# Layer 1's norm sums over all eight chunks in two bf16 parts, one step later; the fold of Wq and Wk by column halves

## What was changed

`HILO`, four bf16 buffers, holds the sums over chunks, of x1 and of its square, each as a high part and a low part. Before, they are taken after chunk 6, and chunk 7 goes into the matmuls as a third operand in bf16 (`cast`). After, chunk 7 is added to the sums in float32 by `stat_chunk(h, 7)`, in the step that `cast` had, then split in two parts; the matmuls come one step later, with two operands for each sum in place of three. `HILO` moves 4096 columns up, to the buffers of chunk 7's mix, and the plain sum of the last two chunks lies where `HILO` was. The fold runs over the first column half for all eight row blocks and then over the second, and a y unit waits for its own column half.

```diff
--- before.py
+++ after.py
@@ -428,9 +428,9 @@
             x_tok[h, e] = dma(SYN, fp(X1 + e * 2048, 1024), xt[e * 128:(e + 1) * 128, h * HT:(h + 1) * HT], x1_sem[e])
 
 
-        acc_tok = {}
+        acc_tok, hl_tok = {}, {}
         sq_free = [None]
-        HILO = [TMP + i * 1024 for i in range(4)]
+        HILO = [TMP + 4096 + i * 1024 for i in range(4)]
 
         def stat_chunk(h, e):
             accx, accq, sq = fp(ACCX, 1024), fp(ACCQ, 1024), fp(SQ, 1024)
@@ -443,17 +443,28 @@
                 return
             t = ACT.did(se.activation(sq, xe, AF.Square))
             DVE.after()
-            DVE.did(ve.tensor_add(accx, fp(X1, 1024) if e == 1 else accx, xe))
+
+            src = fp(X1, 1024) if e == 1 else fp(TMP, 1024) if e == 7 else accx
+            accx = fp(TMP, 1024) if e >= 6 else accx
+            if e == 6:
+                DVE.after(mix_free[0])
+            ta = DVE.did(ve.tensor_add(accx, src, xe))
+            if e == 7:
+                DVE.after(ta)
+                hilo(0, accx)
             DVE.after(t, acc_tok[h])
             sq_free[0] = acc_tok[h] = DVE.did(ve.tensor_add(accq, accq, sq))
-            if e < 6:
-                return
-
-            for i, a in enumerate((accx, accq)):
-                DVE.after(mix_free[0])
-                t = DVE.did(ve.tensor_copy(bf(HILO[2 * i], 1024), a))
-                DVE.after(t)
-                acc_tok[h] = DVE.did(ve.tensor_sub(bf(HILO[2 * i + 1], 1024), a, bf(HILO[2 * i], 1024)))
+            if e == 7:
+                DVE.after(acc_tok[h])
+                acc_tok[h] = hilo(1, accq)
+
+        def hilo(i, a):
+
+            DVE.after(mix_free[1])
+            t = DVE.did(ve.tensor_copy(bf(HILO[2 * i], 1024), a))
+            DVE.after(t)
+            hl_tok[i] = DVE.did(ve.tensor_sub(bf(HILO[2 * i + 1], 1024), a, bf(HILO[2 * i], 1024)))
+            return hl_tok[i]
 
         def down_mix(h, e, kd, k):
             gslot = GG + (e % 2) * 1024
@@ -518,26 +529,15 @@
         def ln1_steps(h, xn_ready):
             XR, XK = XRH[h], XKH[h]
             st = {}
-            xb, sq = bf(SQ, 1024), bf(SQ + 1024, 1024)
             stats = [(fp(ST, 512), fp(ST + 1024, 512)), (fp(SQ, 512), fp(SQ + 1024, 512))]
 
-            def cast():
-                xe = fp(X1 + 7 * 2048, 1024)
-                DVE.after(x1_tok[h, 7], acc_tok[h])
-                st["xb"] = DVE.did(ve.tensor_copy(xb, xe))
-                ACT.after(x1_tok[h, 7], sq_free[0])
-                st["sq"] = ACT.did(se.activation(sq, xe, AF.Square))
-
             def sums():
-                for s in range(2):
-                    c = slice(s * 512, (s + 1) * 512)
-                    hl = [bf(o, 1024)[:, c] for o in HILO]
-                    PE.after(acc_tok[h], st["xb"])
-                    b = bank()
-                    st["mx", s] = (b, mms(ps(b), [(ones[:], r) for r in (hl[0], hl[1], xb[:, c])]))
-                    PE.after(st["sq"])
-                    b = bank()
-                    st["mq", s] = (b, mms(ps(b), [(ones[:], r) for r in (hl[2], hl[3], sq[:, c])]))
+                for i, key in enumerate(("mx", "mq")):
+                    PE.after(hl_tok[i])
+                    for s in range(2):
+                        b = bank()
+                        st[key, s] = (b, mms(ps(b), [(ones[:], bf(HILO[2 * i + k], 1024)[:, s * 512:(s + 1) * 512])
+                                                     for k in range(2)]))
 
             def stat():
                 tok = [None, None]
@@ -570,7 +570,7 @@
                 DVE.after(t, st["rstd"][s], xn_ready)
                 xn1_tok[h, s] = mul(dst, tq, rb)
 
-            steps = [lambda: None, cast, lambda: (sums(), stat())]
+            steps = [lambda: None, lambda: stat_chunk(h, 7), lambda: None, lambda: (sums(), stat())]
             for s in range(2):
                 for q in range(2):
                     steps.append(lambda q=q, s=s: affine(q, s))
@@ -761,15 +761,15 @@
 
 
         PE.after(fold_tok)
-        aq_tok = None
-        for c in range(NC8):
-            for hf in range(2):
+        aq_tok = {}
+        for hf in range(2):
+            for c in range(NC8):
                 b = bank()
                 mm = mms(ps(b), [(S[:, WQ + e * 1024 + c * 128:WQ + e * 1024 + (c + 1) * 128],
                                   S[:, WK + e * 1024 + hf * 512:WK + e * 1024 + (hf + 1) * 512]) for e in range(NC8)])
                 ACT.after(mm, t_free, *go_tok)
-                aq_tok = ACT.did(se.activation(bf(AQK + c * 1024 + hf * 512, 512), ps(b), AF.Identity))
-                bank_free[b] = aq_tok
+                aq_tok[hf] = ACT.did(se.activation(bf(AQK + c * 1024 + hf * 512, 512), ps(b), AF.Identity))
+                bank_free[b] = aq_tok[hf]
         fold_pe = mm
 
         VV, YY = X1, XRK
@@ -792,7 +792,7 @@
             bank_free[b] = v_tok[tt, hf]
 
         def y_unit(e, q):
-            PE.after(aq_tok)
+            PE.after(aq_tok[e // 4])
             b = bank()
             mm = mms(ps(b), [(S[:, AQK + c * 1024 + e * 128:AQK + c * 1024 + (e + 1) * 128], xn_span(q // 2, c, q % 2))
                              for c in range(NC8)])
```

## The computation

```python
def _layernorm(x, axis=-1, eps=1e-5):
    m = jnp.mean(x, axis=axis, keepdims=True)
    v = jnp.var(x, axis=axis, keepdims=True)
    return (x - m) / jnp.sqrt(v + eps)
...
    # layer 1
    xn = _layernorm(x, axis=-1)
    s = _L1_attn_ref(xn, L1_attn_W_qkv)      # softmax(q k^T / 32) v
    g = _silu(_L1_ffn_ref(xn, L1_ffn_W_r, L1_ffn_W_k, L1_ffn_W_v, L1_ffn_mu_r, L1_ffn_mu_k))
    x = x + s * g
```

## Baseline

| what | value |
|---|---|
| median of 3 runs | 1169.31 us (1169.23 to 1169.34) |
| the profiled execution's own time | 1169.7 us |
| its span, slowest core | 1168.7 us (cores: 1166.6 to 1168.7) |
| TensorE (PE) busy | 1142.5 us, 98%, 5284 instructions |
| VectorE (DVE) busy | 510.9 us, 44% |
| ScalarE (ACT) busy | 291.0 us, 25% |
| chain that ended last | PE PS L156 97%, DMA S<-xtok 1% |
| granted TensorE clock by core | 0.997 to 1.0 |

### Its profile

How to read it: one execution, slowest core, us unless ns; L and a number is a source line. 1 busy time by engine, 2 the same in 40 slices (tenths; PEclk the granted TensorE clock), 3 DMA queues, 4 the chain that set the end, 5 groups by cost and what they waited for, 6 DMA issues and landing times.

```text
span 1168.7 us, 15009 instructions; the slowest of 8 cores (1166.6 to 1168.7 us)
## 1 busy us (share of the span) xinstructions
PE 1142.5 (98%) x5284; PEld 525.3 (45%) x5390; DVE 510.9 (44%) x604; ACT 291.0 (25%) x365; POOL 172.2 (15%) x321
## 2 busy tenths in 40 slices
PE   4999999999999999999999999999999999999998
PEld 3444444444444444444444444444444444444444
DVE  4233331555657663225566884011133333433344
ACT  4211111122123111112212733533112233322310
POOL 3222221110111111101011122221000000011121
PEclk8999999999999999999999999999999999999999
DMA  8996677544554765545543579994010122465676
GB/s 203 219 148 101 91 122 185 109 108 103 119 104 73 166 122 79 85 82 104 109 105 57 88 123 153 157 153 118 1 19 19 37 37 45 85 119 115 140 177 169
DMA packets 91402, 126.91 MB, mean 109 GB/s; under 512 B 48192, under 2 KB 48448, under 8 KB 91328
## 3 DMA queue, kind: packets, MB, share of 16 engines
q0 software_dynamic: 35200, 77.61, 40.7%
q1 hardware_dynamic: 56128, 48.33, 15.2%
HBM read 159.47 MB, written 20.97 MB: 154 GB/s over the span
## 4 chain that ended last, share of the span: by engine, by line
PE 97%; DMA 1%; issue 1%; DVE 1%; ACT 0%; SPq 0%; POOL 0%; DVEq 0%; ACTq 0%; POOLq 0%
PE PS L156 97%; DMA S<-xtok 1%; PE PS L293 0%; SPq L127 0%; DVE S L284 0%; DVE BN L243 0%; ACT S L281 0%; DVE BN L244 0%; DVE S L160 0%; ACT S L309 0%; POOL MV L264 0%; DVE S L306 0%; ACT S L771 0%; DVE MV L246 0%; DVE S L889 0%
## 5 line engine op out<-in xcount | busy, mean ns | idle before, releaser
L156 PE MATMUL PS<-S 128*128 128x512 bf16 x5158 | 1128.9, 378 | 7.3 <-ACT S L771 0.9
L156 PEld LDWEIGHTS PS<-S 128*128 128x128 bf16 x5264 | 514.7, 98 | 619.4 <-issue 3.9
L160 DVE TENSOR_TENSOR S<-S,PS 128x512 bf16<-128x512 bf16 x96 | 66.0, 688 | 180.9 <-PE PS L156 172.2
L404 ACT ACTIVATE S<-PS 128x512 bf16<-128x512 f32 x96 | 57.3, 597 | 256.5 <-PE PS L156 190.3
L855 ACT ACTIVATE S<-PS,CB 128x2048 bf16<-128x2048 f32 x16 | 31.5, 1967 | 182.4 <-DVE CB L850 182.4
L848 DVE TENSOR_REDUCE CB<-PS 128x1 f32<-128x1024 f32 x32 | 39.2, 1225 | 72.3 <-PE PS L156 72.3
L127 POOL DMA_DIRECT2D S<-x1s x32 | 17.3, 539 | 338.6 <-DVE S L889 314.5
L127 POOL DMA_DIRECT2D S<-wg x48 | 28.4, 592 | 233.4 <-PE PS L156 230.9
L469 ACT ACTIVATE S<-PS 128x512 bf16<-128x512 f32 x32 | 19.1, 597 | 172.9 <-PE PS L156 172.9
L748 DVE SCALAR_TENSOR_TENSOR S<-S,PS 128x1024 f32<-128x1024 f32 x16 | 19.5, 1221 | 83.9 <-PE PS L156 83.5
L160 DVE TENSOR_TENSOR S<-PS,S 128x512 f32<-128x512 f32 (+1 forms) x33 | 22.3, 676 | 67.2 <-PE PS L156 67.0
(11 more groups left out here) (74 smaller groups left out, 431.2 us busy)
## 6 DMA issues: line engine op xcount, KB each, us to landing
S<-wg POOLq DMA_DIRECT2D x48, 256.0 KB, 4.9
S<-wu POOLq DMA_DIRECT2D x48, 256.0 KB, 5.7
S<-wd POOLq DMA_DIRECT2D x16, 768.0 KB, 7.8
S<-xtok SPq DMA_DIRECT2D x16, 512.0 KB, 10.5
S<-xt SPq DMA_DIRECT2D x16, 512.0 KB, 16.4
x1s<-S SPq DMA_DIRECT2D x16, 512.0 KB, 2.6
S<-x1s POOLq DMA_DIRECT2D x32, 256.0 KB, 5.4
out<-S SPq DMA_DIRECT2D x31, 256.0 KB, 4.8
```

Source lines behind the costliest of these rows:

```text
L156: ins = te.matmul(dst, l, r, start=(i == 0), stop=(i == n - 1))
L160: return DVE.did(ve.tensor_mul(o, a, b))
L404: at = ACT.did(se.activation(sil, ps(bg), AF.Silu, scale=1.0 / 127.0))
```

## Measured

The kernel needs nearly the same time, 0.2% less.

The changed kernel takes 1166.60 us (median of 15 runs, 1166.14 to 1167.34) against 1169.2 us for the kernel before: a ratio of 0.998, 95% interval 0.9972 to 0.9987. The medians are 2.6 us apart, 0.22%; the interval reaches from 1.5 to 3.3 us, so it does not tell whether the gain is over 0.2%. Some executions of several kernels, the one before among them, took 20 to 223 us longer, with the four cores of a die, or all eight, at a mean granted clock of 0.83 to 0.98; they are left out of all comparisons and medians.

The account below looks back on a forecast made before the run. TensorE, busy for 98% of the span, was taken to bound the kernel; 1.7 us for eight matmuls and 0.9 us for the fold's wait sum to 2.6 us less. Forecast 1166.7 us, range 1166.0 to 1168.2 us, 8 times in 10.

Parts of the forecast that it names:

- Eight matmuls less are 1.7 us: Layer 1's two norm sums: each takes 8 matmuls with ones, not 12; 8 x 0.216 = 1.7 us less.
- The fold's last copy no longer holds TensorE: Before the first y unit: the fold's last copy holds TensorE for 0.9 us, and that wait goes whole.
- The eighth chunk's add and split fit ahead of the sums: Second half, VectorE: add and split end near 650.3 us, square sums needed from 651.1 us; 0.6 to 0.8 us to spare.
- The work behind it on VectorE moves later at no cost: VectorE after the split: everything moves 3.5 us later, where it has several microseconds of slack.
- The other side: Second half's split ends late if VectorE's earlier work doesn't move up: TensorE waits 2 to 3 us, time about 1169.5 us.

## Review

### Why the prediction was right

The forecast was 1166.7 us (1166.0 to 1168.2), a drop of 2.6 us; measured were 1166.6 us and a drop of 2.6 us. The main cause: TensorE sets the time throughout (98% busy), and the change takes eight matmuls of 0.216 us and one wait of about 1 us from it, without adding a wait of its own. The norm sums' part alone took 1.6 us off, the fold's part alone 1.1 us. That forecast and median agree to 0.1 us is partly luck: the interval of the gain is 1.5 to 3.3 us, and on a core with full clock the stretch that holds both parts became 3.0 us shorter. The sum lacked 0.16 us of the fold's wait and 0.18 us at the sums.

- **Eight matmuls less are 1.7 us.** Right. With a third operand put back in every sum, and nothing else, the kernel took 1167.8 us, and the stretch of TensorE's work that holds all eight was 1.7 us longer. They count in full because the next work of TensorE was ready each time. Not foreseen was that the old third operand, a copy of chunk 7, came 0.18 us late at the second sums on every core; that went as well. By the Trainium skill, "TensorE: Matmul & The Clock Gate", section "Wait — 56ns, not 53.3ns?", matmuls of 512 columns start 215.7 ns apart at 2.4 GHz; the traces here agree (eight with ones took 1.73 us up to the next unit, 0.216 us each).
- **The fold's last copy no longer holds TensorE.** Right in kind, slightly small in size: the prediction took the idle row, 0.9 us, which leaves out 0.16 us of what the wait costs. The fold's part alone shortened the stretch around it by 1.0 us, and took 1.1 us off the time. What works is only that a y unit waits for the copies of its own column half. With the old loop order and that narrower wait the kernel took 1166.7 us and had no wait at the fold either, because the last copy of the first column half then lies one group of eight matmuls (1.73 us) ahead of the fold's last copy.
- **The eighth chunk's add and split fit ahead of the sums, with 0.6 to 0.8 us to spare.** Right. On a core with full clock the last split ended at 647.42 us and was needed at about 648.0 us. It fits for the two reasons that were given. The sums come one unit (3.46 us) later: with them one step earlier, and nothing else changed, TensorE waited 2.94 us for the split. And the residual add, with which VectorE ends chunk 7 of x1 and on which the chain depends, comes earlier: from the end of the mix's matmuls it is 9.3 us to the end of that add before and 6.8 us after (the mix's end is taken as the sums' start less three units before and four after). The two splits that stood ahead of the mix on VectorE took 4.3 us; 2.5 us of that are won, as forecast, since VectorE now waits 1.4 us for ScalarE and 0.4 us for TensorE there. No run takes this second reason away alone; without the 2.5 us the split would end some 1.9 us too late, an estimate from the same rows.
- **The work behind it on VectorE moves later at no cost.** Right: VectorE is busy for 3.5 us more in all (514.4 against 510.9 us on the slowest cores), and no TensorE wait on it appears after the sums.
- **The other side was priced too low.** The strongest way to be wrong was that the split came late: a wait of 2 to 3 us, 1169.5 us. That did not happen in the changed kernel, but a run with the sums one step earlier shows what such waits cost: there they were 2.94 and 0.70 us, and the time was 1172.0 us, not the 1170.2 us that the waits and the changed kernel's time add up to. Each wait costs 0.16 us more than its row, and on three of eight cores the clock granted to TensorE fell after the longer one (0.69 to 0.73 as the mean of the next 5 us, a mix of the levels of 2.4 and 1.2 GHz), which cost each of them about 2 us. The Trainium skill, same page, section "What's actually happening", gives 1.2 GHz as the level of an idle TensorE, which activity releases; these three cores show a fall after idling, and the five others, after waits of 2.78 to 2.94 us, don't.

The 1.1 us and the 1.6 us are each close to what the timed executions can resolve (intervals of about 2 us in width). That they are two separate effects rests on the traces, where each one is seen alone.

### What to carry to other kernels

Where one engine sets the whole time, moving an operation from it to an engine with idle time gains the time that the operation took of the busy one, if the other engine's chain ends before the busy one needs its result. Write out that chain by its rows, and find the step at which it fits. A wait on "the last of all copies" at a stage's border is worth splitting by what each consumer really reads; here that alone was enough. Waits of 0.7 and 2.9 us let in on TensorE cost 5.4 us, twice what the whole change gave: leave the chain a spare unit rather than a tight one. Look also at where rows of the busy engine fail to overlap: a break of 0.18 us stands in no list of waits.

### What the runs showed of the hardware

- A wait of 2.6 to 2.9 us on TensorE was followed by a lower granted clock on three of eight cores of one execution and not on the others: cores 0, 1 and 7 (waits of 2.94, 2.63 and 2.78 us) lost 1.7 to 2.2 us each; cores 2 to 6 nothing, after waits of 2.78 to 2.94 us. The length of the wait does not tell them apart; what does stays open. No core's clock fell after the waits of 0.7 us in the first half.
- A TensorE wait costs about 0.16 us more than its idle row. The row counts from the modelled end of a matmul, 0.379 us after its start, while the next could have started after 0.216 us. For the fold's wait that gives 0.89 + 0.16 = 1.05 us, and the copy of the first y unit came 1.0 us earlier when the wait was taken out. At an idle row of 0.70 us, four matmuls and the wait took 1.73 us from start to start: 4 x 0.216 + 0.87.
- In the profiled executions of the kernel before and after, TensorE ran at or near full clock on all eight cores at once, 98% busy: mean granted clocks of 0.997 to 1.000, 0.216 us for 512 columns. The same page of the Trainium skill, section "Why this matters for your kernels", says to expect 13/16 of the clock when three or more cores of a die run dense matmuls; these two executions don't show it, which says nothing of others.
